# Output stages of a scan block on 8 cores: branch plus input summed by identity products on TensorE and evicted by ScalarE, instead of added by VectorE

## What was changed

In the six background output stages VectorE's addition of branch (`F2`) and input (`A2`) is gone. TensorE multiplies each of the two f32 tiles by a 128x128 f32 identity and accumulates both in a PSUM bank (product "s"), and ScalarE copies the bank to the store buffer `G2`. The s product of channel block k stands ahead of the down product of block k+3 in TensorE's program; the banks are thus taken in the order s, dn, ffn. ScalarE's copy stands at the same step. The store and the reuse of `F2` wait for these instead of for `o_add`. VectorE's remaining work of a block is due one step earlier, and ScalarE's gate activations also one step earlier from block 3 on. The tail stages keep VectorE's addition.

```diff
--- before
+++ after
@@ -176,7 +176,7 @@
-    NPROD = {"F": 60, "O": 57, "P": 16}
+    NPROD = {"F": 60, "O": 65, "P": 16}
...
+    RSEQ = [x for o in range(11) for x in (
+        ([("s", o - 3)] if o >= 3 else [])
+        + ([("dn", o), ("ffn", o)] if o < 8 else []))]
+    RO = {x: 41 + i for i, x in enumerate(RSEQ)}
...
-                  + [41 + o for o in range(16)]), "P": []}
+                  + [RO[k, o] for o in range(8) for k in ("dn", "ffn")]), "P": []}
...
@@ -534,7 +543,7 @@
             q_out_store(q, u, b, t0, o)
 
     def q_out_store(q, u, b, t0, o):
-        q.wait_ge(s["o_add"], 8 * u + o + 1)
+        done(q, Q0[("O", u)] + RO["s", o])
...
@@ -878,9 +887,23 @@
                         lhsT=sl(wst, w_slot(w) + g * 1024 + k * 128, 128),
                         rhs=BA(H2 + k * 512), start=(k == 0), stop=(k == 7))
                 ins.then_inc(s["mm"], 1)
-        for o in range(8):
+        for o in range(11):
+            if o >= 3:
+                yield DN + 7 * o // 2 - 1
+                k = o - 3
+                n, q = 8 * u + k, q0 + RO["s", k]
+                t.wait_ge(s["xt_ld%d" % (k % 2)], 16 * (n // 2 + 1))
+                t.wait_ge(s["og"], 2 * n + 2)
+                t_free(t, q)
+                t.matmul(out=bank(q), lhsT=idf.ap(),
+                         rhs=FA(F2 + (k % 2) * 512), start=True, stop=False)
+                t.matmul(out=bank(q), lhsT=idf.ap(),
+                         rhs=FA(A2 + (k % 2) * 512), start=False, stop=True
+                         ).then_inc(s["mm"], 1)
+            if o >= 8:
+                continue
             yield DN + 7 * o // 2
-            q, w = q0 + 41 + 2 * o, w0 + 24 + 2 * o
+            q, w = q0 + RO["dn", o], w0 + 24 + 2 * o
             t.wait_ge(s["ws%d" % (w % 4)], 16 * (w // 4 + 1))
             t_free(t, q)
             for k in range(16):
@@ -1345,16 +1368,27 @@
                 done(a, q - 4)
             a.activation(out=FA(C2 + (o % 2) * 512), in_=bank(q), func=AF.Tanh,
                          scale=0.5).then_inc(s["th"], 1)
-        for o in range(8):
-            q = q0 + 41 + 2 * o
+        for o in range(11):
+            if o >= 3:
+                k = o - 3
+                n, q = 8 * u + k, q0 + RO["s", k]
+                yield DN + 7 * o // 2 - 1
+                a.wait_ge(s["mm"], q + 1)
+                if n >= 2:
+                    a.wait_ge(s["o_st%d" % (k % 2)], 16 * (n // 2))
+                a.activation(out=FA(G2 + (k % 2) * 512), in_=bank(q),
+                             func=AF.Copy).then_inc(s["ev%d" % (q % 2)], 1)
+            if o >= 8:
+                continue
+            q = q0 + RO["dn", o]
             yield DN + 7 * o // 2 + 1
             a.wait_ge(s["mm"], q + 1)
             if o >= 2:
                 a.wait_ge(s["og"], 2 * (8 * u + o - 1))
             a.activation(out=FA(D2 + (o % 2) * 512), in_=bank(q), func=AF.Copy,
                          scale=0.5).then_inc(s["ev%d" % (q % 2)], 1)
-            yield DN + 7 * o // 2 + 4
-            done(a, q0 + 42 + 2 * o)
+            yield DN + 7 * o // 2 + (3 if o >= 3 else 4)
+            done(a, q0 + RO["ffn", o])
             a.activation(out=FA(C2 + (o % 2) * 512),
                          in_=FA(B2 + (o % 2) * 512), func=AF.Tanh,
                          scale=sl(hws, o, 1), bias=sl(hfb, o, 1)
...
@@ -1622,53 +1656,42 @@
...
-        for o in range(10):
+        for o in range(9):
             n = 8 * u + o
             if o < 8:
-                q = q0 + 41 + 2 * o
+                q = q0 + RO["ffn", o]
                 yield DN + 7 * o // 2 + 3, False
-                v.wait_ge(s["mm"], q + 2)
+                v.wait_ge(s["mm"], q + 1)
                 if o == 0:
                     v.wait_ge(s["xsc_ld"], 16 * (u + 1))
                 if o >= 2:
                     v.wait_ge(s["zt"], 2 * (n - 1))
-                v.tensor_tensor(out=FA(B2 + (o % 2) * 512), in0=bank(q + 1),
+                v.tensor_tensor(out=FA(B2 + (o % 2) * 512), in0=bank(q),
                                 in1=FA(XSC), op=ALU.mult
-                                ).then_inc(s["ev%d" % ((q + 1) % 2)], 1)
+                                ).then_inc(s["ev%d" % (q % 2)], 1)
             if o == 0:
                 continue
             k, n = o - 1, n - 1
-            yield DN + 7 * k // 2 + 8, True
-            if k < 8:
-                v.wait_ge(s["zt"], 2 * n + 2)
-                v.scalar_tensor_tensor(out=FA(E2 + (k % 2) * 512),
-                                       in0=FA(C2 + (k % 2) * 512), scalar=1.0,
-                                       in1=FA(E2 + (k % 2) * 512), op0=ALU.add,
-                                       op1=ALU.mult).then_inc(s["og"], 1)
-            if k:
-                p = (k - 1) % 2
-                v.wait_ge(s["xt_ld%d" % p], 16 * ((n - 1) // 2 + 1))
-                if n >= 3:
-                    v.wait_ge(s["o_st%d" % p], 16 * ((n - 1) // 2))
-                v.wait_ge(s["og"], 2 * n)
-                v.tensor_tensor(out=FA(G2 + p * 512), in0=FA(F2 + p * 512),
-                                in1=FA(A2 + p * 512), op=ALU.add
-                                ).then_inc(s["o_add"], 1)
-            if k < 8:
-                v.wait_ge(s["og"], 2 * n + 1)
-                done(v, q0 + 41 + 2 * k)
-                if k >= 2:
-                    v.wait_ge(s["o_add"], n - 1)
-                v.tensor_tensor(out=FA(F2 + (k % 2) * 512),
-                                in0=FA(E2 + (k % 2) * 512),
-                                in1=FA(D2 + (k % 2) * 512), op=ALU.mult
-                                ).then_inc(s["og"], 1)
+            yield DN + 7 * k // 2 + 7, True
+            v.wait_ge(s["zt"], 2 * n + 2)
+            v.scalar_tensor_tensor(out=FA(E2 + (k % 2) * 512),
+                                   in0=FA(C2 + (k % 2) * 512), scalar=1.0,
+                                   in1=FA(E2 + (k % 2) * 512), op0=ALU.add,
+                                   op1=ALU.mult).then_inc(s["og"], 1)
+            v.wait_ge(s["og"], 2 * n + 1)
+            done(v, q0 + RO["dn", k])
+            if k >= 2:
+                v.wait_ge(s["mm"], q0 + RO["s", k - 2] + 1)
+            v.tensor_tensor(out=FA(F2 + (k % 2) * 512),
+                            in0=FA(E2 + (k % 2) * 512),
+                            in1=FA(D2 + (k % 2) * 512), op=ALU.mult
+                            ).then_inc(s["og"], 1)
...
```

More of the change, by code:

```diff
@@ L296, in in_order, with out_done @@
             live = live[1:] + ([] if at is None else [(at, k, g)])
+    def out_done(e):
+        all_done(e, Q0[("O", 5)] + NPROD["O"])
     def front_done(e, n):
@@ L555, in q_tail_store @@
         u, o = 6 + j // 8, j % 8
-        q.wait_ge(s["o_add"], 48 + j + 1)
+        q.wait_ge(s["o_add"], j + 1)
         q.dma_start(out=out_t[u // 4, o * 128:(o + 1) * 128,
@@ L584, in q_tail @@
         all_done(q, QT0)
-        q.wait_ge(s["o_add"], 48)
+        out_done(q)
         q.wait_ge(s["y_st"], 16 * 31)
@@ L1370, in a_tail_sq @@
             if o == 0:
-                a.wait_ge(s["o_add"], 48)
+                out_done(a)
             if v and o >= 4:
@@ L1670, in v_tail_x1 @@
         if i == 0:
-            v.wait_ge(s["o_add"], 48)
+            out_done(v)
         if i == 8:
@@ L1715, in v_tail_sum @@
         v.wait_ge(s["tdn"], j + 1)
-        v.wait_ge(s["o_add"], n - 1)
+        if j >= 2:
+            v.wait_ge(s["o_add"], j - 1)
         v.tensor_tensor(out=FA(F2 + (j % 2) * 512),
```

## What the kernel has to compute

```python
xn = _layernorm(x, axis=-1)
s = attn_ref(xn, ...)      # pointwise conv, 48-state scan, out_proj, gated MLP
g = _silu(ffn_ref(xn, ffn_weight, ffn_bias))   # per-token / per-channel quantised
x = x + s * g
# inside attn_ref, ds = 48:
def step(h, inp):
    dt_t, b_t, c_t, u_t = inp
    a_bar = jnp.exp(dt_t[..., None] * A[None, :, None, :])
    h = a_bar * h + (dt_t * u_t)[..., None] * b_t[:, :, None, :]
    y_t = jnp.einsum('bhds,bhs->bhd', h, c_t)
    return (h, y_t)
...
y = y @ out_proj_w.T + out_proj_b
x1 = residual + y
h2 = _rmsnorm(x1, norm2_w)
mlp = jax.nn.silu(h2 @ gate_w.T) * (h2 @ up_w.T) @ down_w.T
return x1 + mlp
```

## Where the time went without the edit

| | |
|---|---|
| median of 3 runs | 5449.39 us (5447.9 to 5483.98) |
| profiled execution, its own time | 5474.69 us |
| its span, slowest core (all cores) | 5473.0 us (5416.8 to 5473.0) |
| VectorE (DVE) busy | 4861.8 us, 89% |
| GpSimd (POOL) busy | 3325.5 us, 61% |
| TensorE (PE) busy | 3247.7 us, 59% |
| ScalarE (ACT) busy | 2810.0 us, 51% |
| granted TensorE clock, cores 0-3 / cores 4-7 | 0.749 / 0.728 |

### One profiled run, no edit

The page is one execution under the profiler, slowest core; times in us unless marked ns, Lnnn a source line. Parts: engine busy times, 40 slices in busy tenths (PEclk is TensorE's granted clock), DMA queues, the critical chain, the costliest instruction groups (busy, mean ns, idle before and its releaser), DMA issues.

```text
span 5473.0 us, 51815 instructions; the slowest of 8 cores (5416.8 to 5473.0 us)
## 1 busy us (share of the span) xinstructions
PE 3247.7 (59%) x10435; PEld 1197.2 (22%) x10640; DVE 4861.8 (89%) x2946; ACT 2810.0 (51%) x4280; POOL 3325.5 (61%) x1596
## 2 busy tenths in 40 slices
PE   3853564733564756557456475766766856733489
PEld 2311221300221312222122131222222312200133
DVE  3169999999999999999999999999999999999623
ACT  3545767745766644444576775445444444434211
POOL 3036767677767666666676766666666666677400
PEclk9975685955685978788668597777766778755678
DMA  7644657622444444444334344344443444421335
GB/s 89 137 129 90 106 139 93 146 56 60 83 119 73 125 110 104 119 106 108 91 79 123 75 126 108 106 119 113 106 111 104 114 110 104 111 53 48 89 129 166
DMA packets 299621, 571.55 MB, mean 104 GB/s; under 512 B 59504, under 2 KB 116720, under 8 KB 298672
## 3 DMA queue, kind: packets, MB, share of 16 engines
q1 hardware_dynamic: 298032, 551.43, 40.6%
q0 software_dynamic: 1280, 16.78, 2.8%
HBM read 502.31 MB, written 99.37 MB: 110 GB/s over the span
## 4 chain that ended last, share of the span: by engine, by line
DVE 46%; issue 22%; PE 13%; ACT 11%; DMA 4%; SPq 1%; POOL 1%; DVEq 1%; ACTq 0%; POOLq 0%
DVE hb L1770 36%; DVE wb L1752 6%; ACT pa L1418 5%; PE pg L803 4%; PE pa L941 1%; PE py L948 1%; PE pa L963 1%; ACT cy L1423 1%; DMA g_xsc<-nat 1%; POOL mb L1850 1%; DMA wst<-g_op 1%; PE pg L876 1%; PE pg L829 1%; DVE ba L1622 1%; PE pg L816 1%
## 5 line engine op out<-in xcount | busy, mean ns | idle before, releaser
L1850 POOL TENSOR_TENSOR mb<-hb,bcl 128x1024 bf16<-128x1024 f32 x1536 | 3264.9, 2126 | 1788.1 <-DVE wb L1752 1522.9
L1418 ACT ACTIVATE pa<-dtr,cols 128x1024 f32<-128x1024 f32 x1536 | 1713.5, 1116 | 1969.4 <-DVE hb L1770 1961.6
L1004 PE MATMUL py<-mb,sel 128*128 128x512 bf16 x3005 | 1186.7, 502 | 1447.1 <-POOL mb L1850 1367.6
L1770 DVE TENSOR_TENSOR_SCAN hb<-pa,cy,wb 128x1024 f32<-128x1024 f32 x768 | 1760.1, 2330 | 33.1 <-ACT pa L1418 28.9
L1770 DVE TENSOR_TENSOR_SCAN hb<-pa,wb 128x1024 f32<-128x1024 f32 x768 | 1709.2, 2268 | 42.7 <-ACT cy L1423 40.0
L1752 DVE TENSOR_TENSOR wb<-dur,bcl 128x3072 bf16<-128x3072 bf16 x512 | 931.5, 1819 | 12.2 <-DMA dur<-g_du 12.2
L1004 PEld LDWEIGHTS py<-mb,sel 128*128 128x128 bf16 x3072 | 274.8, 106 | 2287.3 <-issue 2206.6
L876 PE MATMUL pg<-ba,wst 128*128 128x512 bf16 x1501 | 459.3, 463 | 231.0 <-DVE fa L1615 161.8
L829 PE MATMUL pg<-ba,wst 128*128 128x512 bf16 x1250 | 324.4, 404 | 112.0 <-ACT fa L1309 101.8
L876 PEld LDWEIGHTS pg<-ba,wst 128*128 128x128 bf16 x1536 | 165.3, 113 | 517.7 <-issue 460.6
L889 PE MATMUL pg<-ba,wst 128*128 128x512 bf16 x752 | 226.9, 465 | 39.5 <-ACT fa L1354 37.2
(11 more groups left out here) (187 smaller groups left out, 2768.3 us busy)
## 6 DMA issues: line engine op xcount, KB each, us to landing
dtr<-g_dt SPq DMA_DIRECT2D x256, 512.0 KB
dur<-g_du SPq DMA_DIRECT2D x256, 256.0 KB
wst<-g_gu SPq DMA_DIRECT2D x128, 512.0 KB, 3.8
wst<-g_dn SPq DMA_DIRECT2D x64, 512.0 KB, 6.1
wst<-g_bcw SPq DMA_DIRECT2D x96, 256.0 KB, 4.0
fa<-x SPq DMA_DIRECT2D x32, 512.0 KB, 11.0
g_xn<-fa SPq DMA_DIRECT2D x32, 512.0 KB, 20.7
wst<-g_pw SPq DMA_DIRECT2D x64, 256.0 KB, 6.2
```

The costliest lines, as they stand in the source:

```text
L1004: i = t.matmul(out=sl(py, hf * 512, 512), lhsT=sl(sel, d8 * 128, 128), rhs=sl(mb, (J % 4) * TN + hf * 512, 512), start=first, stop=last, s ...
L1418: a.activation(out=sl(pa, (J % 2) * TN, TN), in_=sl(dtr, (dd % 3) * TN, TN), func=AF.Exp, scale=col(C_A + ti)).then_inc(s["exp"], 1)
L1770: v.tensor_tensor_scan(out=sl(hb, (J % 3) * TN, TN), data0=sl(pa, (J % 2) * TN, TN), data1=sl(wb, (g % 2) * 3072 + (j % 3) * TN, TN), init ...
L1850: g.tensor_tensor(out=sl(mb, (J % 4) * TN, TN), in0=sl(hb, (J % 3) * TN, TN), in1=sl(bcl, ((c % 2) * 12 + 6 + ti) * TN, TN), op=ALU.mult). ...
```

## On the chip

New time over old: 1.0134, so slower.

| | before | changed |
|---|---|---|
| median | 5458.31 us (4 runs) | 5536.64 us (4 runs, 5512.37 to 5562.27) |
| profiled execution, its own time | 5474.69 us | 5542.85 us |
| span of the slowest core (all) | 5473.0 us (5416.8 to 5473.0) | 5541.1 us (5481.7 to 5541.1) |
| VectorE busy | 4861.8 us | 4838.9 us |
| VectorE idle (span less busy) | 611.2 us | 702.2 us |

The ratio to the kernel before is 1.0134, 95% interval 1.0092 to 1.0176: slower, by about 73 us (0.0134 x 5458; 50 to 96). The ratios of this document are estimates over the fast runs with an interval, and not the quotients of the medians (here 1.0144). VectorE has 22.9 us less of busy time and 91 us more of idle time.

The account below looks back on a forecast made before the run. The prediction took the loop to be bound by VectorE and summed -30 (additions) - 14 (load waits) + about 23 + 4 (new waits) = -17 us, to 5432 us, range 5405 to 5475.

Parts of the forecast that it names:

- That the kernel is bound by VectorE: In the loop: VectorE is the bound, as idle time ahead of its scans is about 1% of their own time.
- What the additions were worth: Six background output stages: 48 additions, 33.2 us of VectorE's busy time, go and save some 30 us.
- VectorE's wait for x blocks goes, 14 us: Output stages: VectorE's 14.1 us of waits for the input block's load, three times about 4.7 us, counted as -14 us.
- What the new waits cost: VectorE waits behind TensorE's late loads: 5 to 10 us in each of three aligned stages, 1 to 2 us in others.
- TensorE's load costs nothing as such: Output stages: 96 more matmul records, about 110 us of TensorE, 2.3 us per channel block, take no turn on VectorE.
- The sum: Whole kernel: -30 - 14 + about 23 + 4 = -17 us, giving 5432 us.
- The other side that the prediction named: All six stages: late loads and stores delay exponentials, 12 to 15 us per stage, about 5485 us; slower by over 1%: 8%.

## Review

### Why the prediction was wrong

**The cause of the outcome.** The kernel became 1.34% slower (ratio 1.0134, 1.0092 to 1.0176) because TensorE, whose program runs ahead of VectorE's by some loop steps, now has to have the x block (the part of the input that is added), and SyncE's queue issues the load of the third and fourth block of a stage no earlier than before. In the first stage TensorE wanted the third block 2.8 us before its load was issued. TensorE waited 74.3 us for x blocks, and VectorE behind it for the ffn products that come later in TensorE's order: 96.4 us, where it had waited for none. Issuing the store and the x load one channel block earlier, all else kept, brought the changed kernel back to the time of before, ratio 1.0000 (0.9966 to 1.0035). So this one cause is as large as the whole net loss. A smaller one, ScalarE's late copy of the sum, which holds a PSUM bank, stood beside it, and the gain of the change covered it: with both mended the kernel took 0.9955 (0.9921 to 0.9989) of the time before.

**That the kernel is bound by VectorE** held. That 91 us more of idle time less 22.9 us of busy time are the 68 us between the two profiled spans proves nothing, as busy and idle time always add up to the span. What bears it out is that VectorE's waits for the ffn products, as they came and went, account for the times (below), while 101 us more of TensorE work without them cost nothing measurable. The prediction's "about 1%" of idle time ahead of the scans is that of one of their two groups; the other, in the same stretch, has 25.0 us against 856.8 us, 2.9%. Nothing in the sum hangs on it.

**What the additions were worth: mis-sized.** The prediction took some 30 us for 48 additions of 0.69 us, less a little overlap. The timelines show about half of it. The addition stood between two instructions of which the second reads the first's result. Before the change, one channel block's three instructions:

```profile
2230.49 0.72 DVE L1644 SCALAR_TENSOR_TENSOR fa<-fa 128x512 f32<-128x512 f32 x1
2231.12 0.68 DVE L1654 TENSOR_TENSOR fa<-fa 128x512 f32<-128x512 f32 x1
2231.72 0.68 DVE L1662 TENSOR_TENSOR fa<-fa 128x512 f32<-128x512 f32 x1
2232.33 1.75 DVE L1752 TENSOR_TENSOR wb<-dur,bcl 128x3072 bf16<-128x3072 bf16 x1
```

and the two that are left after it:

```profile
2252.54 0.72 DVE L1677 SCALAR_TENSOR_TENSOR fa<-fa 128x512 f32<-128x512 f32 x1
2253.50 0.69 DVE L1685 TENSOR_TENSOR fa<-fa 128x512 f32<-128x512 f32 x1 [0.24 <-DVE fa L1677]
2254.11 1.75 DVE L1776 TENSOR_TENSOR wb<-dur,bcl 128x3072 bf16<-128x3072 bf16 x1
```

From the first start to the start of the next work it was 1.84 us and is 1.57 us: 0.27 us saved, not 0.6 us, and 48 times that is 13 us. An independent instruction starts 0.09 us before the one ahead of it ends (2231.12 against 2230.49 + 0.72), a dependent one 0.24 us after. The addition had been filling this gap. VectorE's totals give nearly the same: 22.9 us less of busy time, 10.1 us more of waiting at the second instruction (11.1 against 1.0), 12.8 us between them. Counted over all six stages of the two traces it is about 16 us, as the last addition of a stage had stood alone and gave 0.64 us. The sums below take 13 us. The Trainium skill, VectorE: DVE Perf Modes, section "The DRAIN you can't avoid", reports eight copies as taking the same time with a semaphore after each as with one after the last; where an instruction waits for the result of the one just ahead, this trace shows the 0.24 us, and the measurement decides.

**VectorE's wait for x blocks goes, 14 us:** right. No VectorE instruction of these stages reads an x block any more.

**What the new waits cost: the step that failed.** The prediction saw that TensorE would want the block several steps earlier, that the load issue doesn't change place, and that it would show on VectorE as a wait for the ffn product. It left open whether VectorE would wait for the exponential instead; the scans' wait for it hardly changed (29.7 us, 28.9 us before). It put 5 to 10 us on each of the three stages whose start is divisible by six and 1 to 2 us on each of the others, 27 us in all. Measured are 16.4 to 22.2 us on the first kind and 12.5 to 13.7 us on the second, 96.4 us in all. Three things were missed:

- The other stages have the same fault. It isn't only SyncE's loop loads that hold the x load back; it stands behind a weight load that waits for ffn product 4, and the sum that needs the x block follows that product by two loop steps. In the second stage the load was issued at 2634.29 us and wanted at 2634.41 us.
- The order of banks. The copy of a stage's first sum stands behind other ScalarE work, and ffn product 3 waits for its bank: 24.3 us of VectorE's waits over six stages. With the copy ahead of the gate activations this wait was gone, and the ratio fell from 1.0134 to 1.0078 (1.0041 to 1.0114).
- A late block delays more than its own sum. The load was worked out for one block in each stage; the fourth block's load is issued behind products that are late already, 20.7 us for VectorE's third wait in each of the six stages.

**TensorE's load costs nothing as such:** right within the noise, and near in size. About 110 us were estimated for 96 more products. Added alone to the kernel before, with its VectorE addition kept, they took 101 us, and the ratio was 1.0001 (0.9971 to 1.0032). In the changed kernel they took 148 us (75 and 73), since more of them ran at the lower clock: 0.87 us a record instead of 0.65 us.

**The sum.** Predicted -30 - 14 + 27 = -17 us; by the traces -13 - 14 + 96 = +69 us, and the ratio gives +73 us. The same account, with 27 us for the 13 and the 14, fits the three variants of the change on the slowest core: with the loads issued one block earlier -27 + 28 = +1 us against a ratio of 1.0000; with the loads earlier and ScalarE's copy ahead of the gate activations -27 + 2 = -25 us against 0.9955, 25 us; with only the copy moved, -27 + 25 for the ffn products + 33 for the exponentials = +31 us against 1.0078, 43 us (22 to 62), within the interval.

**The other side that the prediction named** (in-order engines held by late loads and stores in all six stages, which delays exponentials, 12 to 15 us per stage, 5485 us) came nearest, and a slowdown by over 1% was given 8 in 100. It was right that all six stages pay, and wrong on the way: ScalarE waited for no store, and VectorE waited for ffn products and not for exponentials. It was also too small: 12.5 to 22.2 us per stage, and the additions gave less to set against it.

### What to carry over

When work moves from one engine to another in a software pipeline, compute for each of its inputs when the new engine gets there, not only how long the work takes: here 6.4 us of lead for a load became a deficit of 2.8 us, and moving the load by one block turned a loss of 73 us into none. The Trainium skill, DMA: Bandwidth & Descriptors, section "Rules for kernel authors", says to issue a DMA early and to wait on its semaphore late; the ratios of 1.0134 with the load late and 1.0000 with it one block earlier agree. And before an instruction between two dependent ones is counted as gain, read the gap that it covers: 0.69 us of addition were worth some 0.3 us.

### What the runs showed of the hardware

A long wait of TensorE costs more than itself. Stretches of the changed kernel's first stage (us, busy us and instructions of each engine, granted clock of TensorE, DMA share, GB/s):

```profile
2234.00:2243.00 9.00, 8.90 (x37) 3.79 (x36) 8.76 (x6) 4.92 (x6) 6.40 (x3) 1.00 0.08 26
2243.00:2257.00 14.00, 0.58 (x3) 0.08 (x1) 13.76 (x10) 4.52 (x6) 6.37 (x3) 0.63 0.61 150
2257.60:2261.20 3.60, 3.57 (x5) 1.34 (x6) 0.52 (x1) 0.00 (x0) 0.00 (x0) 0.50 0.00 0
2266.50:2270.00 3.50, 3.50 (x16) 1.41 (x15) 0.72 (x2) 1.61 (x2) 0.32 (x1) 1.00 0.40 139
```

The granted clock was 1.00 (2.4 GHz) while TensorE was busy, and 0.50 (1.2 GHz) in the 3.6 us behind its wait for the x block. The pair of identity products took 2.04 and 1.91 us there against 1.02 us each at the full clock, and the down product 4.49 us against 3.62 us: some 2.8 us of the 11.16 us that VectorE then waited. Behind the earlier wait of 4.96 us for a PSUM bank the granted clock was 0.54, and an ffn product took 3.36 us, where the next one took 1.89 us at 1.00. The Trainium skill, TensorE: Matmul & The Clock Gate, section "What's actually happening", describes a clock gate that is throttled by default and released by activity; this stretch agrees.

That a dependent VectorE instruction starts 0.24 us after the end of the one that it reads (0.23 us on average in the changed kernel's six stages), while an independent one starts 0.09 us before the end of the one ahead, was not expected either.
